# Weight columns made by TensorE from rows, in a graph attention kernel

**Trace summary.** The page is one execution under the profiler, slowest core; times in us unless marked ns, Lnnn a source line. Parts: engine busy times, 40 slices in busy tenths (PEclk is TensorE's granted clock), DMA queues, the critical chain, the costliest instruction groups (busy, mean ns, idle before and its releaser), DMA issues.

```text
span 225.0 us, 4482 instructions; the slowest of 8 cores (222.5 to 225.0 us)
## 1 busy us (share of the span) xinstructions
PE 204.6 (91%) x1717; PEld 119.4 (53%) x1717; DVE 170.2 (76%) x307; ACT 141.2 (63%) x207; POOL 34.3 (15%) x60
## 2 busy tenths in 40 slices
PE   0579977899899897999999999999999999999993
PEld 0369953354555453555555555555655555555551
DVE  0787899899999969999994589999639696552005
ACT  3397869489999948497975477799416275441000
POOL 2477500530000009000000510000006000000000
PEclk9999999999999999999999999999999999999999
DMA  5987999999940008989900297200006941000005
GB/s 124 271 325 141 165 164 161 161 194 169 149 86 4 0 3 114 164 151 174 219 26 3 36 166 173 93 3 0 0 3 93 172 138 69 3 0 3 0 0 186
DMA packets 12905, 23.09 MB, mean 103 GB/s; under 512 B 979, under 2 KB 6611, under 8 KB 12884
## 3 DMA queue, kind: packets, MB, share of 16 engines
q0 software_dynamic: 8112, 14.16, 41.0%
q1 hardware_dynamic: 4624, 8.65, 12.0%
q10 hardware_dynamic: 148, 0.01, 0.0%
HBM read 21.24 MB, written 4.19 MB: 113 GB/s over the span
## 4 chain that ended last, share of the span: by engine, by line
PE 61%; DVE 2%; ACT 2%; issue 1%; DVEq 0%
PE acc L822 18%; PE acc L823 18%; PE acc L821 18%; PE acc_rest L834 2%; PE acc_rest L838 2%; PE acc_rest L836 2%; ACT prob L428 1%; DVE h_lo L529 1%; DVEq L80 0%; PE turn_ps L792 0%; DVE score L635 0%; ACT h_hi L374 0%; DVE gated L617 0%; PE turn_ps L798 0%; DVE x_sb L665 0%
## 5 line engine op out<-in xcount | busy, mean ns | idle before, releaser
L821 PE MATMUL acc<-h_hi,prob_hi 128*128 128x460 f16 x256 | 91.3, 357 | 0.9 <-DVE prob_lo L642 0.9
L823 PE MATMUL acc<-h_hi,prob_lo 128*128 128x460 f16 x256 | 91.4, 357 | 0.0
L822 PE MATMUL acc<-h_lo,prob_hi 128*128 128x460 f16 x256 | 91.4, 357 | 0.0
L428 ACT ACTIVATE prob<-score,dots 128x512 f32<-128x512 f32 x64 | 43.2, 713 | 20.3 <-DVE score L635 20.3
L649 DVE SCALAR_TENSOR_TENSOR prob_lo<-prob,prob_hi 128x1024 f16<-128x1024 f32 x30 | 36.6, 1220 | 11.5 <-ACT prob_hi L443 11.5
L443 ACT ACTIVATE prob_hi<-prob 128x1024 f16<-128x1024 f32 x30 | 31.7, 1057 | 16.8 <-PE acc L823 14.7
L823 PEld LDWEIGHTS acc<-h_hi,prob_lo 128*128 128x128 f16 x256 | 24.8, 97 | 25.0
L821 PEld LDWEIGHTS acc<-h_hi,prob_hi 128*128 128x128 f16 x256 | 24.7, 97 | 20.0 <-DVE prob_lo L642 1.4
L822 PEld LDWEIGHTS acc<-h_lo,prob_hi 128*128 128x128 f16 x256 | 24.8, 97 | 18.6
L316 POOL DMA_DIRECT2D mask<-gate_row x11 | 14.4, 1797 | 128.2 <-ACT gate_row L417 128.2
L635 DVE SCALAR_TENSOR_TENSOR score<-s_row,d_steep,mask 128x512 f32<-128x512 f32 x44 | 31.0, 746 | 0.0
(11 more groups left out here) (72 smaller groups left out, 196.3 us busy)
## 6 DMA issues: line engine op xcount, KB each, us to landing
mask<-in_adj POOLq DMA_DIRECT2D x16, 512.0 KB, 15.7
mask<-gate_row POOLq DMA_DIRECT2D x11, 512.0 KB, 8.4
x_sb<-in_x SPq DMA_DIRECT2D x8, 512.0 KB, 10.3
out<-x_sb SPq DMA_DIRECT2D x16, 256.0 KB, 3.0
w_src_b<-in_w_src SPq DMA_DIRECT2D x1, 256.0 KB, 10.7
score<-in_w_dst ACTq DMA_DIRECT2D x1, 2.0 KB
score<-in_b ACTq DMA_DIRECT2D x1, 0.0 KB
w_sb<-in_w ACTq DMA_DIRECT2D x1, 4.0 KB, 6.9
```

The costliest lines, as they stand in the source:

```text
L428: nc.scalar.activation(prob[:, q % 2, half, :], score[:, q % 2, half, :], ACT.Exp, bias=dots[:, j, 0:1]).then_inc(prob_ready, 1)
L821: nc.tensor.matmul(out_main, p_hi, hi[:, 0:MAIN], start=start, stop=False)
L822: nc.tensor.matmul(out_main, p_hi, lo[:, 0:MAIN], start=False, stop=False)
L823: last = nc.tensor.matmul(out_main, p_lo, hi[:, 0:MAIN], start=False, stop=stop)
```

**Old kernel.**

- time, median of 3: 227.04 us
- the profiled execution's own time: 226.78 us
- its span on the slowest core: 225.0 us
- span of the eight cores: 222.5 to 225.0 us
- PE busy: 204.6 us (91%)
- VectorE busy: 170.2 us (76%)
- ScalarE busy: 141.2 us (63%)
- from issue to landing of the transfer of `w_sb` (4 KB): 6.9 us
- granted TensorE clock, mean of the slowest core: 1.000

**Task.**

```python
# per core: x (2048, 512) float32, adj (2048, 2048) int32
h = jnp.maximum(_layernorm(x, axis=-1), 0.0)
s_src = jnp.einsum('bnh,h->bn', h, attn_w_src)
s_dst = jnp.einsum('bnh,h->bn', h, attn_w_dst)
scores = s_src[:, :, None] + s_dst[:, None, :] + attn_b[0]
scores = jax.nn.leaky_relu(scores, negative_slope=0.2)
adj = adj.astype(jnp.float32) + jnp.eye(N)[None]
scores = jnp.where(adj == 0, -jnp.inf, scores)
attn = jax.nn.softmax(scores, axis=-1)
out = x + jnp.einsum('bij,bjh->bih', attn, h)
```

**Change tried.** The transfer of the columns goes. Instead the w_src row is fetched beside the w_dst row onto one partition, and PE multiplies each block of 128 of either row, as the stationary operand of one row, with a single 1.0, which puts it into one column of `turn_ps`; ScalarE copies the eight columns to `w_sb` after it has taken the broadcast row. The sums of products wait for that copy. The host's array of columns stays an input that nothing reads.

```diff
-        w_dst_row = score[0:1, 0, 0, :]
+        w_rows = score[0:1, 0, :, :]
...
-            act.dma_start(w_dst_row, w_dst.rearrange("(a h) -> a h", a=1)).then_inc(rows_loaded, 16)
+            act.dma_start(w_rows[:, 0, :], w_dst.rearrange("(a h) -> a h", a=1)).then_inc(rows_loaded, 16)
+            act.dma_start(w_rows[:, 1, :], w_src.rearrange("(a h) -> a h", a=1)).then_inc(rows_loaded, 16)
             act.dma_start(bias_row, attn_b.rearrange("(a h) -> a h", a=1)).then_inc(rows_loaded, 16)
-            act.dma_start(w_sb[:, :, :], w_cols).then_inc(columns_loaded, 16)
...
                     nc.scalar.activation(w_dst_b[:, :], acc_rest[:, 0:H], ACT.Copy).then_inc(spread_taken, 1)
+                    nc.scalar.activation(w_sb[:, :, :].rearrange("p f c -> p (f c)"), turn_ps[:, 1, 0:2 * HB],
+                                         ACT.Copy).then_inc(columns_ready, 1)
                     nc.scalar.activation(bias_steep[:, :], turn_ps[:, 0, 0:1], ACT.Copy, scale=STEEP).then_inc(spread_taken, 1)
...
             def sum_dots(k):
                 pe.wait_ge(h_turned_ready, k + 1)
+                if k == 0:
+                    pe.wait_ge(columns_ready, 1)
...
             def spread_first_rows():
 
-                pe.wait_ge(rows_loaded, 32)
+                pe.wait_ge(rows_loaded, 48)
+                for f in range(HB):
+                    for column in range(2):
+                        nc.tensor.matmul(turn_ps[:, 1, 2 * f + column:2 * f + column + 1],
+                                         w_rows[:, column, f * P:(f + 1) * P], ones_row[:, 0:1], start=True, stop=True)
                 nc.tensor.matmul(turn_ps[:, 0, 0:1], ones_row, bias_row, start=True, stop=True)
-                nc.tensor.matmul(acc_rest[:, 0:H], ones_row, w_dst_row, start=True,
+                nc.tensor.matmul(acc_rest[:, 0:H], ones_row, w_rows[:, 0, :], start=True,
                                  stop=True).then_inc(rows_spread, 1)
 
             pe.wait_ge(consts_ready, CONSTS)
             spread_first_rows()
-            pe.wait_ge(columns_loaded, 16)
```

More of the change, by code:

```diff
@@ L145, in gnn_layer @@
         best_ps = turn_ps[:, :, :].rearrange("p w i -> p (w i)").bitcast(F16)[:, 0:C].rearrange("p (w i) -> p w i", w=W)
-        columns_loaded = sem("columns_loaded")
+        columns_ready = sem("columns_ready")
         rows_loaded = sem("rows_loaded")
```

**Predicted.** The change was taken to act in the first 12 us, through ScalarE's wait for the broadcast: +0.9 us on ScalarE minus 1.02 of slack, so 0, with 0.1 either way; 227.1 us, range 226.5 to 227.7.

**Effect.** Run time stayed within half a per cent, up by 0.25%.

The kernel after takes 227.78 us (median of 8 runs, 227.52 to 228.04) against 227.16 us for the kernel before (8 runs, fastest 227.02). The ratio is 1.0025, with a 95% interval of 1.0014 to 1.0035. The ratio and its interval leave out executions more than 1.5% above the fastest of their kernel, here one of 231.78 us of the kernel before.

What follows compares the result with a forecast made beforehand.

Steps and rivals of the forecast that it cites:

- The price of the products: On PE ahead of the broadcast: eight one-column fp32 products, two passes each, about 0.42 us per product, cost 3.4 us.
- The landing of the last row: The bias, now third transfer, comes perhaps 0.3 us later, so PE is done with it at 9.6 us.
- That wait swallows the 0.9: ScalarE, about 0.9 us late after the broadcast, loses that delay in its 1.02 us wait for GpSimd's shift at 19.27.
- catches up in its idle time: PE's turning of tiles begins at about 11.7 us instead of 10.23 and makes up the delay in PE's idle time.
- the adjacency did not move: VectorE waits until 23.20 us for the adjacency transfer and is busiest from there to the main product; that chain stays put.
- the removed transfer of 4 KB: Without the load of the columns, x may land 0.1 us earlier at best.
- The route named for the other side: Passes nearer 0.33 than 0.21 us, ScalarE about 2 us late, main product partly delayed: 228.0 us; slower was given 0.21.

**Why the prediction was wrong.**

**The main cause.** The kernel after takes 227.78 us against 227.16 because the change puts two delays one after the other ahead of the broadcast of w_dst: the last of the three rows lands later, by 1.6 us on the mean of the cores (4.91 to 6.52), and the eight column products take 3.41 us. From there PE has one gap of 0.80 us, before its first sum, on the cores that this path sets, and none from that sum to the broadcast of s (the row scores that it spreads for VectorE), so both delays reach the start of the main product where this path is the later one. In the kernel after that start comes 38.4 us after the last row on five of eight cores, the two slowest among them (7.14 + 38.41 = 45.55 us on one). Either delay alone was hidden: with the w_src row fetched and waited for, but no products, the kernel took 227.43 us against 227.37, and with the products but no further row 227.42 against 227.37. With both, and the columns still loaded, it took 227.98 against 227.45, where the whole change took 228.04 on the same chip. The intervals of these times, some 0.45 to 0.6 us to either side, do not separate them; the mean span of all eight cores does: it rose by 0.09 us with the row alone, by 0.00 with the products alone, by 0.53 with both and by 0.72 with the whole change, each with a standard error of 0.06 to 0.07. With all the work of the change kept, but the broadcast moved ahead of the products, the bias fetched second again and the w_src row third and waited for only after the broadcast, the time was 227.45 against 227.37. And with the products made twice it was 231.46 against 227.37, 3.5 us more than the change costs.

**The price of the products: right.** It was read from single products and from sixteen passes of two columns as 3.4 us; it is 3.41. Few moving columns do not set the price of a pass: it takes 0.21 us with one on a single partition and with two on 128, and a turning of 128 fp32 columns is spaced 0.22 us as well (17.32 to 18.20 for four, core 6 after). That the load of 128 fp32 columns of the stationary operand sets it is likely, but not shown: in the trace a load of that row has a median of 328 ns, more than the spacing, and one of 128 fp16 columns in the main product 97 ns. The Trainium skill, TensorE: Matmul & The Clock Gate, section "Weight-path perf modes — Fast Weight Load (FWL) and DoubleRow", says that the fast load of 128 columns is not used for fp32; the two durations agree with that.

**The landing of the last row: mis-sized.** The prediction put the bias, now the third transfer of its queue, "perhaps 0.3 later"; the issues there are 0.2 to 0.3 us apart. On the core that it used, the first product began at 7.00 instead of 5.49, 1.5 later, and on the mean of the cores the landing moved by 1.6. With the w_src row added and nothing else it was as late (mean 6.35), and with the bias second again it was back (4.89). This term decided the sign: with the products at their full price but the landings of before (mean 4.82), the time did not move. The distance of the issues did not foretell the landing while x was streaming. The Trainium skill, DMA: Bandwidth & Descriptors, section "Queues, rings and completion order", says that a DMA engine takes turns between the queues that it has work for, a packet at a time. That fits with short rows being held up behind x, but no run here separates the turns from other causes: whether it is the third place or the further 2 KB ahead of the bias that costs 1.5 us stays open.

**"That wait swallows the 0.9", and PE "catches up in its idle time": this step failed.** The prediction held that ScalarE's delay would end in its wait of 1.02 us for GpSimd's shift, and that PE, which it had begin turning tiles 1.5 us late, would make that good. On its core, ScalarE took the broadcast 2.2 us late, not 1.1 (12.92 against 10.70), and the wait for the shift did take a part: 0.75 were left at 20.02. But PE began turning 2.6 us late (12.82 against 10.23) and made good only 1.0 of it, most of that in its wait before the first sum, which shrank from 1.54 to 0.80. From there a turned tile and its sum cost PE 2.45 us (17.32 to 19.77), it has no idle time left, ScalarE waits 0.38 us for each of the sums that follow, and the last sums start 1.63 us later (28.02 against 26.39). The slack behind that was not looked for: before, PE waited 1.28 us for VectorE's s_lo until 31.09. That wait is gone, and the broadcast of s starts 0.20 later (31.29 against 31.09); 1.63 less 1.28 would be 0.35, and the rest lies in the ends of products, which the profile models. The main product began 0.16 later on this core.

**One core was read for eight.** The sum was made on the slowest core of one execution, where x and the adjacency came late and their path hid most of the new delay (45.26 to 45.42 us). Cores where x came early, as core 3 (first normalised tile at 7.46 us before, 7.41 after), had been 2 us ahead; they now wait 3.4 us for the broadcast and start the main product at 44.84 instead of 42.72. The metric takes the slowest of eight in every execution. The other path alone would have given this profile 45.2 us at worst (23.07 + 22.1 on core 6); now any core with a late row can be the slowest, and 45.55 us was reached. That difference of about 0.4 us is of the size of the 0.5 to 0.6 measured, not all of it.

**What held.** VectorE's first mask on core 6 came at 23.07 where it had come at 23.20, so the adjacency did not move, and the removed transfer of 4 KB brought no gain that can be seen: with the load kept and both additions made, the time was 227.98 us against 228.04 for the whole change. The route named for the other side, a delay that outlasts ScalarE's wait and reaches the main product in part, was the one that happened, and its 228.0 us is near the 227.78. That nearness is luck: it was put down to passes of 0.33 us, and those stayed at 0.21, while the further delay came from the landing.

**What to carry to other kernels.**

Where two paths meet, look for the slack at every merge behind the change, and on the engine that will carry the delay, not only on the one that shows a wait; an engine without idle time hands a delay on whole, and two delays that are each hidden can show when they are added. A transfer that is to release early work should be issued early and waited for alone: here the order of the small rows and of the products was worth nearly the whole loss. For a time that is the slowest of several cores, make the table of both paths for all cores, as which core is late changes from one execution to the next. Where an effect is smaller than the spread of the slowest core, the mean span of all cores over many executions can tell what the medians cannot.

**What the runs showed of the hardware.**

- A small transfer can land much later for one more in front of it. The bias, 4 bytes, was waited for until 4.1 to 6.6 us as second transfer of ScalarE's queue (means of 4.8 to 4.9 in three kernels) and until 4.6 to 8.0 us as third, behind 2 KB more (means of 6.2 to 6.7 in five profiles), though its issue moved only from about 1.28 to 1.50 us. Place and size were not separated.
- An fp32 product with one row of contraction and one moving column still costs 0.43 us (3.41 for eight, in two passes each), and a pass with two moving columns and 128 rows of contraction costs the same 0.21.
